# Eight buffers for the experts' inner activations, and a newly annealed order of all steps, in a two-layer decoder kernel

## The chip, the cores and the metric

One Trainium2 chip, all 8 cores. Every core runs the same program on its own 4 of the 32 sequences (64 tokens of 128 features each). The metric is the device time of one launch in microseconds on the slowest core; lower is better.

## The reference, cut to what matters

```python
x = LN(x + attention_a0(x))             # 16 heads of 8, causal
x = LN(x + cross_attention_c0(x, ctx, mask))
h = square(relu(einsum('td,edh->teh', x, W1)))      # 8 experts, 256 inner units
x = LN(x + einsum('te,teh,ehd->td', combine, h, W2))  # combine: top 2 of 8, zero elsewhere
x = LN(x + gated_retention_r1(x))       # scores times a decay, no softmax
x = LN(x + attention_c1(attention_s1(x), ctx))
g = mean_over_tokens(gate(x))           # 8 numbers for each sequence
mW1, mW2 = W1f + g @ TW1, W2f + g @ TW2 # weights generated for each sequence
x = LN(x + gelu(x @ mW1.T + mb1) @ mW2.T + mb2)
```

All 8 experts are computed for every token; the combination weights are zero for six of them. Everything is float32 but for masks and fillers.

## The kernel before, in words

The 4 sequences of a core are two **streams**, f (number 0) and s (number 1), of 2 sequences (128 tokens) each. A stream has its own tiles and its own four PSUM banks S, T, M and Y, 2 KB wide. Both walk through the same list of steps (`STAGES`): a0, c0, the experts m0, r1, s1, c1, and the last feed-forward f1. Weights are loaded once and shared; some steps that only prepare weights (`SHARED`) exist once and belong to stream f.

**The order is not written by hand.** `work()` gives for each step its pieces (engine, planned ns, the steps it needs, banks taken and given back). `merged()` plays these pieces through in planned time: it takes the piece that can start first or, within `PATIENCE` ns of it, the one with the longest rest of its chain (`rest`), from which stream s is moved by `LAG` and single steps by `JITTER`. `EARLIEST` holds planned arrival times of loads. The result is one fixed list for each engine, and every engine executes its list in order, with semaphore waits ahead of each piece. PE (line 734 on), ACT (1174 on), DVE (1342 on) and GpSimd (1712 on) run these lists. Where the plan leaves PE idle, `fill` puts matmuls on a blank tile in it (L781).

The places that the change and the prediction touch:

- **Loads** (704 to 770): SP issues them one after the other. After the tokens, contexts and masks comes `sq[:, 4:8]` (L716), the four square weights of c0, with the semaphore `loaded_c0`. The steps `kk c0` (keys of the context, L851) and `vv c0` (values of the context, L881 with `vv`) wait on PE for `loaded_c0` and for the context. Steps of a0 don't. The planned arrival, in `EARLIEST`, is 8000 ns for both.
- **a0**: `projk`, `proj` and `projv` (L840, L826, L881), `qk` (L942, with the mask L947; it takes all four banks), a maximum and two subtractions on DVE (L1484, L1489, L1497), `tp` 0 and 1 (transposes, L963), exponentials on ACT (L1262), `ps` (L974), `pv` (L1008), `oproj` (L1021, L1028), `ln1` and `ln2`, `xt` (L1035).
- **Experts**: `w1` of expert b (L1053) writes a bank S or T; ACT applies the relu into `hr` (L1280). For odd b ACT squares it (L1288), for even b GpSimd does (L1792), into `hid[b % 4]`. `w2` (L1066) reads it. A square waits for the `w2` of expert b - 4, since it overwrites its buffer. The four buffers lie in the tile P.
- **r1**: `xt m0` (L1035), `proj r1` (L826 to L832), rotation on DVE and GpSimd, `qk r1` (L942), `pv r1` (L990), `oproj r1`. `kk c1` and `vv c1` (the context's keys and values for c1) have their place near here; the key copy on ACT (L1246) is four instructions.
- **f1**: `g1` and `gcol` make the sequence gates, `mb` the vector `gall` (L1634 to L1646), `gen1` and `gen2` the generated weights on PE (L1108, L1130), added to the base on DVE (L1654, L1664). For sequence 1 of a stream half of the experts are summed aside: ACT scales 4 tiles (`scaled`, L1310) and GpSimd adds them up one after the other (`addw`, L1774). `gen2` 1 on DVE waits for that sum. `u`, `gelu` and `act` are the inner layer (DVE L1671, L1679, L1685; ACT L1315, L1320), `out` (L1155 to L1165) the last product, then `ln1`, `ln2`, `store` (L1325).

```python
            fn(u.hid[:, b % 4, :], u.hr[:, 1, :], ACT.Square).then_inc(s.sem["hid_T"], 1)   # L1288
```

Of the kernel before, what the change touches and what calls it, by code (L numbers as in the profile page):

```python
# [22 lines left out]
ALU = mybir.AluOpType  # L23
ACT = mybir.ActivationFunctionType
# [10 lines left out]
GT = GB * SEQ  # L35
# [85 lines left out]
def work(stage):  # L121
# [74 lines left out]
    if s == "w1":  # L196
        first = on(("w2", b - 4)) if b >= 4 else []
        if b % 2:
            return [("PE", 440, src, "T", ""), ("ACT", 850, first, "", "T")]
        return [("PE", 440, src, "S", ""), ("ACT", 420, on(("w1", b - 2)) if b > 1 else [], "", "S"), ("Pool", 650, first, "", "")]  # L200
# [25 lines left out]
    if s == "act":  # L226
# [7 lines left out]
LAG = -2000  # L234
# [3 lines left out]
JITTER = {(0, ('cols', 'r1', 0)): -32750, (0, ('g1', 'f1', 0)): 26000, (0, ('gen2', 'f1', 1)): 2250, (0, ('kk', 'c0', 0)): -15500,  # L238
# [1641 lines left out]
```

## Time and profile before

| | |
|---|---|
| median of 3 runs | 115.36 us (115.25 to 115.46) |
| the profiled execution's own time | 115.18 us |
| its span on the slowest core, core 4 | 113.1 us (the others 109.9 to 111.9) |
| busy on core 4: PE, DVE, ACT, GpSimd | 101.9, 83.4, 44.9, 34.8 us |
| fillers within PE's time (L781) | 19.0 us in 56 matmuls |
| bytes read from HBM | 10.92 MB |

The span runs from the first to the last instruction; 2.1 us of the own time lie around it. Busy is not bound: PE has 19.0 us of fillers in its 101.9, and the two streams alternate, so that an engine is often busy with one stream while the other waits. What is late has to be read stage by stage.

### The profile page before, as it was taken

Reading aid. Unit: us, or ns where it says so; the run is one execution under the profiler, and the core shown is the slowest. Engines: PE = TensorE matmul, PEld = TensorE weight load, DVE = VectorE, ACT = ScalarE, POOL = GpSimd, SP = SyncE. Lnnn points to the kernel's source line nnn. Section 1 sums busy time; section 2 is a strip of 40 time slices with the busy share of each in tenths; the row PEclk is TensorE's granted clock in tenths of the full one; section 3 lists DMA queues with packets and bytes.
Section 4 is the critical chain, followed back from the end, with each engine's and each line's share of the span. In section 5 each row is a group of like instructions: output and inputs, shape, how many; then the busy total and the mean of one; then the engine's idle time right before and its main releaser. Section 6 shows DMA issues by size and latency. Waiting matters only on the chain.

```text
span 113.1 us, 3322 instructions; the slowest of 8 cores (109.9 to 113.1 us)
## 1 busy us (share of the span) xinstructions
PE 101.9 (90%) x1319; PEld 70.4 (62%) x1319; DVE 83.4 (74%) x234; ACT 44.9 (40%) x118; POOL 34.8 (31%) x58
## 2 busy tenths in 40 slices
PE   5988998999999999999884999998999999989960
PEld 2554674556599999867454756663687645573450
DVE  6639998798757586887871588968946766995871
ACT  2322614253256863278140152551440447474200
POOL 5000596540223534121100450000003308989021
PEclk9999999999999999999997699999999999999998
DMA  3648471763545315634343369985600000000001
GB/s 86 136 101 130 93 177 67 178 192 104 182 146 170 93 44 139 125 64 135 107 88 96 62 159 339 262 210 88 149 0 6 0 0 0 0 6 0 0 0 46
DMA packets 8414, 11.25 MB, mean 99 GB/s; under 512 B 2120, under 2 KB 4432, under 8 KB 8400
## 3 DMA queue, kind: packets, MB, share of 16 engines
q1 hardware_dynamic: 7680, 10.75, 37.1%
q10 hardware_dynamic: 720, 0.30, 1.1%
q8 instruction: 10, 0.16, 0.7%
q14 instruction: 4, 0.03, 0.1%
HBM read 10.92 MB, written 0.13 MB: 98 GB/s over the span
## 4 chain that ended last, share of the span: by engine, by line
PE 61%; DVE 12%; POOL 11%; issue 6%; ACT 6%; POOLq 1%; ACTq 0%; DVEq 0%
PE s_psum L781 8%; POOL f_addw L1774 5%; POOL s_addw L1774 5%; PE s_psum L963 4%; PE f_psum L963 4%; PE s_psum L1053 3%; PE f_psum L1053 3%; PE f_psum L1066 3%; PE s_psum L1066 3%; PE s_psum L942 3%; PE s_psum L974 2%; DVE s_mx L1484 2%; PE f_psum L974 2%; PE f_psum L942 2%; PE f_psum L1008 2%
## 5 line engine op out<-in xcount | busy, mean ns | idle before, releaser
L1784 POOL TENSOR_TENSOR s_rstd<-s_ve,con 128x1 f32<-128x1 f32 x6 | 3.4, 566 | 39.8 <-DVE s_ve L1541 39.8
L781 PE MATMUL s_psum<-blank 128*128 128x512 bf16 x37 | 12.3, 436 | 1.2 <-DVE blank L1688 1.2
L1262 ACT ACTIVATE f_PT<-f_psum 128x512 f32<-128x512 f32 x8 | 4.7, 597 | 7.9 <-PE f_psum L963 7.9
L781 PE MATMUL f_psum<-blank 128*128 128x512 bf16 x19 | 6.7, 393 | 0.0
L1262 ACT ACTIVATE s_PT<-s_psum 128x512 f32<-128x512 f32 x8 | 4.6, 594 | 4.6 <-PE s_psum L963 4.6
L781 PEld LDWEIGHTS s_psum<-blank 128*128 128x128 bf16 x37 | 4.0, 114 | 3.8 <-issue 1.6
L1484 DVE TENSOR_REDUCE s_mx<-s_psum 128x16 f32<-128x1024 f32 x4 | 4.9, 1222 | 1.5 <-PE s_psum L947 1.2
L1730 POOL TENSOR_TENSOR s_xb<-s_x,row 128x128 f32<-128x128 f32 x4 | 1.8, 456 | 11.2 <-DMA row<-in_rows 10.1
L963 PE MATMUL s_psum<-con,s_P 128*128 128x128 f32 x32 | 4.8, 283 | 0.5 <-DVE s_P L1489 0.4
L963 PE MATMUL f_psum<-con,f_P 128*128 128x128 f32 x32 | 5.0, 285 | 0.2
L1053 PE MATMUL f_psum<-f_xT,w_sb 128*128 128x128 f32 x32 | 4.9, 281 | 0.0
L1280 ACT ACTIVATE f_K<-f_psum 128x256 f32<-128x256 f32 x8 | 3.0, 379 | 4.6 <-PE f_psum L1053 4.6
L1484 DVE TENSOR_REDUCE f_mx<-f_psum 128x16 f32<-128x1024 f32 x4 | 4.9, 1215 | 0.0
L1784 POOL TENSOR_TENSOR f_rstd<-f_ve,con 128x1 f32<-128x1 f32 x6 | 3.3, 552 | 4.9 <-DVE f_ve L1541 4.9
L1066 PE MATMUL f_psum<-w_sb,f_P 128*128 128x128 f32 x32 | 4.8, 277 | 0.0
L1066 PE MATMUL s_psum<-w_sb,s_P 128*128 128x128 f32 x32 | 4.7, 275 | 0.0
L963 PEld LDWEIGHTS s_psum<-con,s_P 128*128 128x128 f32 x32 | 3.4, 140 | 2.0 <-DVE s_P L1489 1.3
L1053 PE MATMUL s_psum<-s_xT,w_sb 128*128 128x128 f32 x32 | 4.6, 281 | 0.0
L1774 POOL TENSOR_TENSOR f_addw<-f_scaled,f_addw 128x512 f32<-128x512 f32 x3 | 4.4, 1459 | 0.4
L1504 DVE RECIPROCAL f_rz<-f_psum 128x128 f32<-128x128 f32 x4 | 3.8, 956 | 0.9 <-PE f_psum L974 0.8
L1066 PEld LDWEIGHTS f_psum<-w_sb,f_P 128*128 128x128 f32 x32 | 4.1, 192 | 0.2 <-ACT f_P L1288 0.2
L963 PEld LDWEIGHTS f_psum<-con,f_P 128*128 128x128 f32 x32 | 3.4, 141 | 1.4 <-issue 0.5
(379 smaller groups left out, 277.6 us busy)
## 6 DMA issues: line engine op xcount, KB each, us to landing
w_sb<-in_moe_w SPq DMA_DIRECT2D x8, 256.0 KB, 4.0
tw_sb<-in_ff_tw SPq DMA_DIRECT2D x16, 128.0 KB, 3.9
tw_sb<-in_ff_tw SPq DMA_DIRECT2D x4, 512.0 KB, 5.4
tw_plain<-in_ff_tw SPq DMA_DIRECT2D x4, 256.0 KB, 4.2
sq<-in_squares SPq DMA_DIRECT2D x3, 256.0 KB, 2.7
base<-in_ff_w SPq DMA_DIRECT2D x8, 64.0 KB, 2.4
row<-in_rows SPq DMA_DIRECT2D x1, 388.0 KB, 4.2
sq<-in_squares SPq DMA_DIRECT2D x3, 128.0 KB, 4.8
```

Source lines behind the costliest of these rows:

```text
L781: mm(bank, blank[:, 0:128], blank[:, :], start=True, stop=True)
L942: last = mm(bank[64 * q:64 * q + 64, 0:256].rearrange("p (j k) -> p j k", k=SEQ), u.Q[p, 64 * q:64 * q + 64], (u.Kc if l in CROSS else u.K ...
L963: last = nc.tensor.transpose(s.bank[bank][:, 128 * n:128 * n + 128], u.P[:, b, 128 * n:128 * n + 128], ident)
L974: last = mm(T[32 * g:32 * g + 32, 0:GT], C("ones")[:, 32 * jp:32 * jp + 32], u.PT[:, g % 2, g // 2, jp, :], start=(jp == 0), stop=(jp == 1))
L1053: last = mm(s.bank[bank][:, GT * n:GT * n + GT], w1_sb[:, b, 128 * n:128 * n + 128], X[:, :], start=True, stop=True)
L1066: last = mm(s.bank[bank][:, 128 * t:128 * t + 128], u.hid[:, b % 4, GT * n + 128 * t:GT * n + 128 * t + 128], w2_sb[:, 2 * b + n, :], star ...
L1262: fn(u.PT[:, b, :, :, :].rearrange("p a c q -> p (a c q)"), s.bank[bank][:, :], ACT.Exp, scale=SCALE).then_inc(s.sem["free_" + bank], 1)
L1280: fn(u.hr[:, b % 2, :], s.bank[bank][:, 0:2 * GT], ACT.Relu).then_inc(s.sem["free_" + bank], 1)
L1484: v.tensor_reduce(u.mx[:, :].rearrange("p (n h) -> p n h", n=4), s.psum[:, :, 0:256].rearrange("p n (h k) -> p n h k", k=SEQ), AX.X, ALU.max)\
L1504: v.reciprocal(u.rz[:, :], T[:, 0:GT]).then_inc(s.sem["free_T"], 1)
L1774: tt(u.addw[:, :], u.scaled[:, e, :], u.addw[:, :] if e else base2[:, :], ALU.add).then_inc(s.sem["added"], 1)
L1784: tt(u.rstd[:, :], u.ve[:, :], C("neghalf"), ALU.pow).then_inc(s.sem["rstd"], 1)
```

## The change

1. `hid` has eight buffers: experts 0 to 3 in the tile P as before, 4 to 7 in the tile PT (whose first half later holds generated weights). The waits of the squares for the `w2` of four experts before are gone, on ACT and on GpSimd, and with them the same condition in the plan. The plan's odd `w1` now names the ACT piece's need for the `w1` two before.
2. `LAG` goes from -2000 to 2000, and `JITTER` is a new table. The order of all engines is new.

```diff
     if s == "w1":
-        first = on(("w2", b - 4)) if b >= 4 else []
+        first = []
         if b % 2:
-            return [("PE", 440, src, "T", ""), ("ACT", 850, first, "", "T")]
+            return [("PE", 440, src, "T", ""), ("ACT", 850, first + (on(("w1", b - 2)) if b > 1 else []), "", "T")]
...
-LAG = -2000
+LAG = 2000
...
-JITTER = {(0, ('cols', 'r1', 0)): -32750, (0, ('g1', 'f1', 0)): 26000, (0, ('gen2', 'f1', 1)): 2250, (0, ('kk', 'c0', 0)): -15500,
+JITTER = {(0, ('cols', 'r1', 0)): 4000, (0, ('fuse2', 'c1', 0)): -16000, (0, ('gate', 'r1', 0)): 4500, (0, ('gen1', 'f1', 0)): -2000,
...
+            PT_all = u.PT[:, :, :, :, :].rearrange("p n a b c -> p (n a b c)")
...
-            u.hr, u.hid = K.rearrange("p (e n) -> p e n", e=2), u.P[:, :, :].rearrange("p a (c n) -> p (a c) n", c=2)
+            u.hr = K.rearrange("p (e n) -> p e n", e=2)
+            held = [u.P[:, :, :].rearrange("p a n -> p (a n)"), PT_all]
+            u.hid = [held[e // 4][:, 2 * GT * (e % 4):2 * GT * (e % 4) + 2 * GT] for e in range(E0)]
...
-                            if due := w.same_kind(s, "full_M", ("w2", l, b, k), 4):
-                                act.wait_ge(s.sem["full_M"], due.count)
-                            fn(u.hid[:, b % 4, :], u.hr[:, 1, :], ACT.Square).then_inc(s.sem["hid_T"], 1)
+                            fn(u.hid[b], u.hr[:, 1, :], ACT.Square).then_inc(s.sem["hid_T"], 1)
...
-                        if due := w.same_kind(s, "full_Y", ("w2", l, b, k), 4):
-                            pool.wait_ge(s.sem["full_Y"], due.count)
-                        tt(u.hid[:, b % 4, :], u.hr[:, 0, :], u.hr[:, 0, :], ALU.mult).then_inc(s.sem["hid_S"], 1)
+                        tt(u.hid[b], u.hr[:, 0, :], u.hr[:, 0, :], ALU.mult).then_inc(s.sem["hid_S"], 1)
```

The lists that `merged()` makes of it, where the prediction speaks of them (the list of SP, the loads, is the same):

```
PE, start        before: f.projk f.proj f.qk s.projk s.proj s.projv s.qk f.tp0 f.tp1 f.projv f.ps s.tp0 s.tp1 f.pv s.ps s.pv
                         f.oproj s.kk(c0) s.oproj s.vv(c0) f.vv(c0) f.kk(c0) s.xt s.proj(c0) f.xt s.qk(c0)
                 after:  f.projk f.proj f.qk s.projv s.projk s.proj s.vv(c0) f.tp0 s.qk f.tp1 f.projv f.ps s.tp0 f.pv f.kk(c0)
                         s.tp1 f.oproj s.ps s.pv f.vv(c0) f.xt s.oproj f.proj(c0) s.kk(c0) f.qk(c0)
PE, experts      before: s leads from w1 0 on; the last four w2 are f.w2 4 to 7
                 after:  f leads; the last five w2 are s.w2 3 to 7
PE, around r1    before: s.xt f.kk(c1) s.projv s.proj f.xt s.vv(c1) f.projv s.kk(c1) f.proj f.vv(c1) s.qk f.cols f.qk s.gate s.pv f.gate f.pv s.oproj f.oproj
                 after:  f.xt s.kk(c1) f.proj f.projv s.vv(c1) f.gate s.xt s.projv s.proj f.qk s.gate f.fuse1 s.qk f.pv f.kk(c1) s.pv f.oproj s.oproj
PE, f1           before: s.xt s.g1 s.split s.gcol f.xt f.g1 s.mb s.gen1(1) s.gen1(0) f.gcol f.split s.gen2(1) f.mb ...
                 after:  f.xt s.oproj f.g1 f.split f.gcol s.xt s.g1 f.gen1(1) f.mb s.gcol f.gen1(0) s.split f.gen2(1) s.gen1(1) s.mb ...
GpSimd, f1       before: the four additions of s, then those of f;  after: those of f, then those of s
DVE, end         before: s.u s.gen2(1) s.gelu f.u s.act f.gen2(1) f.gelu s.gen2(0) f.act f.gen2(0) s.ln1 f.ln1 s.ln2 f.ln2
                 after:  f.u f.gen2(1) s.u f.gelu s.gelu f.gen2(0) f.act s.act s.gen2(0) s.gen2(1) f.ln1 s.ln1 f.ln2 s.ln2
```

## Rows read from the trace of the kernel before

**Rows 1.** The profile page, part 1, core 4: busy time of each engine.

```profile
PE 101.9 (90%) x1319; PEld 70.4 (62%) x1319; DVE 83.4 (74%) x234; ACT 44.9 (40%) x118; POOL 34.8 (31%) x58
```

**Rows 2.** Busy time by stretch, experts, core 4; behind the engines: clock, DMA, GB/s.

```profile
31.00:47.00 16.00, 16.00 (x167) 15.55 (x166) 11.17 (x51) 9.38 (x28) 5.54 (x10) 1.00 0.41 118
```

**Rows 3.** Timeline, GpSimd's additions of f1: start us, us, engine, line, what.

```profile
94.52 4.12 POOL L1774 TENSOR_TENSOR s_addw<-s_scaled,s_addw 128x512 f32<-128x512 f32 x3
...
100.01 4.67 POOL L1774 TENSOR_TENSOR f_addw<-f_scaled,f_addw 128x512 f32<-128x512 f32 x3
```

**Rows 4.** Timeline, after the last addition, core 4.

```profile
104.78 0.69 DVE L1664 TENSOR_TENSOR f_mW<-f_psum,f_addw 128x512 f32<-128x512 f32 x1 [1.24 <-POOL f_addw L1774]
...
108.14 1.07 PE L1165 MATMUL f_psum<-f_mW,f_K 128*64 128x128 f32 x16
...
111.07 0.35 ACTq L1325 DMA_DIRECT2D out_dram<-f_x  x1
```

**Rows 5.** Line L716, load of c0's weights, core 4: issue, us to landing.

```profile
L716 SPq DMA_DIRECT2D sq<-in_squares x1: 432/432/432, 5.4 to 5.4; - x1
...
DMA to landing us min/median/max: 7.3/7.3/7.3
```

**Rows 6.** The same line on core 2.

```profile
L716 SPq DMA_DIRECT2D sq<-in_squares x1: 432/432/432, 5.6 to 5.6; - x1
...
DMA to landing us min/median/max: 4.4/4.4/4.4
```

**Rows 7.** The same line on core 3.

```profile
L716 SPq DMA_DIRECT2D sq<-in_squares x1: 429/429/429, 5.8 to 5.8; - x1
...
DMA to landing us min/median/max: 7.7/7.7/7.7
```

**Rows 8.** Timeline, start, core 4: second score product, first transposes.

```profile
8.86 0.69 PE L942 MATMUL s_psum<-s_K,s_Q 32*64 32x256 f32 x16 [0.81 <-ACT s_V L1237]
...
10.17 1.23 PE L963 MATMUL f_psum<-con,f_P 128*128 128x128 f32 x8
```

**Rows 9.** Timelines, first transposes on core 2, then on core 3.

```profile
9.63 1.23 PE L963 MATMUL f_psum<-con,f_P 128*128 128x128 f32 x8
...
10.22 1.23 PE L963 MATMUL f_psum<-con,f_P 128*128 128x128 f32 x8
```

**Rows 10.** Busy time by stretch around a pause of PE, core 4; columns as in rows 2.

```profile
59.00:60.00 1.00, 0.00 (x0) 0.00 (x0) 0.29 (x1) 0.06 (x1) 0.00 (x0) 1.00 0.46 131
...
61.00:62.00 1.00, 1.00 (x42) 0.83 (x23) 0.29 (x1) 0.00 (x0) 0.00 (x0) 0.51 0.10 25
```

**Rows 11.** Chain that ended last, core 4: start us, us, what.

```profile
58.97 1.82 issue
...
92.30 0.73 ACT s_scaled L1310
```

**Rows 12.** Chain that ended last, core 0.

```profile
58.66 1.28 issue
...
90.59 0.73 ACT s_scaled L1310
```

**Rows 13.** Waits, longest in total first: GpSimd's squares of stream f.

```profile
POOL f_P L1792 <- ACT f_K L1280: 5.0, 3, 1.8
```

**Rows 14.** Timeline, last expert, core 4.

```profile
47.12 0.52 PEld L1066 LDWEIGHTS f_psum<-w_sb,f_P 128*128 128x128 f32 x4 [0.23 <-ACT f_P L1288]
```

**Rows 15.** Timeline, from the experts into r1, stream s leading.

```profile
47.79 0.33 PE L1035 MATMUL s_psum<-con,s_x 128*128 128x128 f32 x1
...
53.70 0.69 PE L942 MATMUL s_psum<-s_K,s_Q 32*64 32x256 f32 x16 [0.26 <-ACT s_Kc L1246]
...
57.12 0.86 PE L990 MATMUL s_psum<-s_PT,s_Vr 64*32 64x64 f32 x64
```

**Rows 16.** Timeline, start of f1, core 4.

```profile
86.58 0.33 PE L1035 MATMUL s_psum<-con,s_x 128*128 128x128 f32 x1
...
90.91 1.92 PE L1108 MATMUL s_psum<-tw_sb,s_gpair 128*32 128x512 f32 x16
```

More of the change, by code:

```diff
@@ L1065, in emit @@
                             for n in range(2):
-                                last = mm(s.bank[bank][:, 128 * t:128 * t + 128], u.hid[:, b % 4, GT * n + 128 * t:GT * n + 128 * t + 128],
+                                last = mm(s.bank[bank][:, 128 * t:128 * t + 128], u.hid[b][:, GT * n + 128 * t:GT * n + 128 * t + 128],
                                           w2_sb[:, 2 * b + n, :], start=(n == 0), stop=(n == 1))
```

24 rows, old and new, of the table JITTER are left out of this document.

## The prediction

> **What bounds the kernel now.** I read the page first. PE is busy for 90% of core 4's span and DVE for 74% [rows 1], but 19.0 us of PE's time are fillers, so neither is a bound from end to end. The busy time by stretch shows where one is: in the experts PE is busy in 16.00 of 16.00 us, at full clock [rows 2]. There the end moves only with the start and with PE's work. The timeline of f1 shows another bound. GpSimd makes eight additions one behind the other; three of stream s take 4.12 us and the last three of stream f 4.67 us, ending at 104.68 [rows 3]. All that is left waits for that end: DVE adds the sum at 104.78, the last product of f starts at 108.14, and the store of f goes out at 111.07 [rows 4]. So the time is roughly: when the leading stream has its gates, plus eight additions, plus 6.39 us (111.07 - 104.68). Between start and f1 the streams alternate, and what counts is how soon the leading one comes through.
>
> A measurement of this kernel tells about 0.2% (0.23 us) from no change. The profiled execution took 115.18 us, 0.18 below the median; I sum against 115.18.
>
> **The start.** PE's list now has vv(c0) of s ahead of the first transposes of f and of the second score product. That step waits for the load of c0's weights. On core 4 the load is issued at 5.4 and lands 7.3 us later [rows 5], at 12.75; the plan has it at 8.0. On core 2 it lands at 10.0 [rows 6], on core 3 at 13.5 [rows 7]. Before, PE made the second score product at 8.86 and the first transposes at 10.17 [rows 8], and vv(c0) long after the landing. Now everything behind it in PE's list waits too: f's transposes, s's score product, and through these the exponentials on ACT and the maximum of s on DVE. With 0.5 us for vv(c0) and its handing on, f's transposes start at 12.75 + 0.5 = 13.3 instead of 10.17: **+3.1 us**. The same sum gives 10.0 + 0.5 - 9.63 = +0.9 on core 2 and 13.5 + 0.5 - 10.22 = +3.8 on core 3 [rows 9]; these are the ends of my range for it. What could hide it? DVE takes f's maximum earlier, since s.projk is now behind it, but f's transposes are held by PE and gain nothing. The keys and values of c0 that are brought forward fill PE's gaps, but after the wait the stream's next pieces go PE, ACT, DVE by turns, and there was hardly a DVE gap to give back. So I let it pass on in full.
>
> **The clock.** Before, PE was through with the projections at 8.05, 0.81 us ahead of the score product [rows 8]. Now it would stand from about 8.1 to 12.75, 4.6 us (1.9 and 5.4 us on cores 2 and 3). The trace shows a shorter pause: in the second from 59.0 to 60.0 PE did nothing, and from 61.0 the granted clock is 0.51, the level of 1.2 GHz [rows 10]. Its price comes from two cores. On core 4 the pause of 1.82 us ends at 60.79 and the scaling for the additions starts at 92.30, 31.51 us later [rows 11]; on core 0 a pause of 1.28 us ends at 59.94 and the same piece starts at 90.59, 30.65 us later [rows 12]. The fallen clock costs the difference, **+0.9 us** (0, if it doesn't fall, to 1.8, twice that, for a stage whose chain is denser in PE). I take it as falling on the slowest core, since the pause is over twice the one that did it.
>
> **The buffers.** A square of expert b + 4 no longer waits for w2 of b. The waits show none of that kind: GpSimd's squares waited 5.0 us for ACT's relu and for nothing else of note [rows 13], and PE, which bounds the stage, waited for a square once, 0.23 us [rows 14]. **-0.2 us**, between 0 and -0.6 (three such waits, if the old order hid some). The cover is PE's work of the other stream. The dropped waits were on ACT and GpSimd, which are not full there. The tile PT is free: c0's products have read it before, and r1 writes it after the last w2. The named need of an odd w1 for the one before costs nothing, as ACT's list is in order anyway.
>
> **Around r1.** Before, s.xt ran at 47.79 and s's score product at 53.70, at the last held 0.26 us by the key copy on ACT; s.pv came at 57.12, 9.33 us behind xt [rows 15]. Now f leads, its proj comes at once behind xt, kk(c1) of f and its copy of four ACT pieces go behind f.pv, and f.oproj no longer stands behind the other stream's gate. ACT then has this copy, fuse2 and the copy of vv(c1) ahead of xT of f, which is just hidden by the layer norm. I take **-0.6 us** (from -1.3, nearly the whole 5.91 us from xt to scores shortened as DVE's part allows, to +1.0, if the copies on ACT are not hidden). The moves of cols, fuse1, prep and natural carry small pieces past gaps: 0. GpSimd's list only swaps streams elsewhere, and SP's list is the same.
>
> **The start of f1.** Before, s.xt at 86.58 led to the scaling at 92.30, 5.7 us. Now f.mb stands behind f.gcol, s.g1 and one half of gen1, half of 1.92 us [rows 16], but no longer behind f.xt and f.g1. **+0.4 us** (-0.5 to +1.0, a half gen1 whole).
>
> **The end.** Before, DVE stood at gen2(1) of f until the sum came, with f's gelu behind it. This is why 6.39 us were left: a gelu, a tanh, a product and one more addition of 0.69 us each came after the sum. Now the last sum is that of s, and gen2(1) of s is DVE's last piece ahead of the layer norms. After the sum remain 0.1 us of wait, 0.69 us for the addition, and from the last product to the store 111.07 - 108.14 = 2.93 us: 3.7 us. That is 6.39 - 3.7 = -2.7 us, if DVE gets there in time. During the four additions of s it has eight pieces of 0.69 us, 5.5 us and what they wait for ACT, against some 6 us of additions, so it comes about even. Against it stands what rows 3 show: three additions took 4.12 us beside few DVE pieces and 4.67 us beside s's gelu and act. The second group now has the gelu and act of both streams beside it, so I add one such difference, 0.5 us: **-2.2 us** (-2.7 to -0.5, if DVE is late by most of a gelu chain).
>
> The Trainium skill (GPSIMD Engine Reference, "Key points") says that GpSimd shares its SBUF interfaces with DVE and contends with DVE instructions that have two SBUF inputs, as gelu and act have. By that rule only such pieces cost, four beside the second group instead of two, which is the half microsecond again; if every DVE piece cost, it would be 1 us.
>
> **The sum.** 3.1 + 0.9 - 0.2 - 0.6 + 0.4 - 2.2 = +1.4 us on 115.18: **116.6 us**.
>
> **The rivals.**
>
> 1. *The start is made good.* The wait on c0's weights stays, but the leading stream, with PE's c0 work done early and DVE's maximum taken earlier, catches up half of it, or the slowest core is one whose load lands by 11. For it: core 2 has its load at 10.0, and the plan is better everywhere else. Against it: DVE has nothing to do in the pause, and its pieces are then all still to come. Start and clock together would be +2.0 or less instead of +4.0; with the rest as above 115.18 + 2.0 - 2.6 = 114.6 us at most, and 112.6 with no wait at all. It decides for faster from a start cost under 2.4 us. Chance 0.31.
> 2. *The clock stays up.* On core 0 a pause of 1.28 us left the clock alone; fillers run right before and soon after the new pause. Then 115.7 us, about +0.5. Chance 0.20, of which 0.09 within 0.2%. The Trainium skill (TensorE: Matmul & The Clock Gate, "HAM oscillation — how this bites in real kernels") has PE throttled after a wait for a transfer; by that rule this rival falls and the forecast stands.
> 3. *The end gains little.* DVE comes late to gen2(1) of s, because the gelus of both streams and their tanhs on ACT now stand between f.gen2(1) and it; the layer norms of both streams wait for that one piece. At -0.5 instead of -2.2 the time is 118.3 us. It decides when the eight pieces and their waits on ACT outlast the additions by 1.7 us. Chance 0.13.
> 4. *The buffers do more than the waits show*, or the change doesn't do what it says at the experts: -0.6 or 0 instead of -0.2, 116.2 or 116.8 us. It can't turn the sign, and is counted in the forecast.
>
> **The numbers.** The forecast has 0.36: 116.6, with its own range 115.9 to 117.6. Faster by over 0.2%: rival 1 and a small part of the others, 0.32. Within 0.2%: 0.10. Slower: 0.58. The range takes in most of rival 1 (down to 113.8), rival 2 and most of rival 3 (up to 118.3), and leaves out a start without a wait, and the worst end.
>
> **What the profile would show.** Right: PE idle ahead of L881 of stream s until the load lands, f's first transposes near 13.3, a granted clock near 0.5 after it; PE full in the experts, for the same 15 to 16 us, only later; f's additions before s's, the store some 3.7 us after the last addition. Wrong: f's transposes before 11 on most cores; the experts starting less than 2 us later than before; DVE still in gelu or act when the last addition ends.

## The result, and the profile after

The changed kernel takes **120.02 us** (median of 4 executions, 119.34 to 120.61) beside 115.38 us for the kernel before on the same chip: a ratio of 1.040, 95% interval 1.033 to 1.047. It is slower. The forecast had the sign and said 116.6 us; its range ended at 118.3. Some executions of any kernel here run with the clock of one die's cores lowered: the medians below are over all executions of a run, the ratios over the undisturbed ones alone.

The profiled execution took 119.34 us, the lowest of the four; its slowest core is core 0. The numbers of lines differ: PE's and ACT's are 5 higher than before, DVE's and GpSimd's 3. First the spans and the granted clock of all cores.

```profile
core 0: 117.1 us, clock 0.969
core 1: 112.1 us, clock 0.997
core 2: 116.7 us, clock 0.971
...
core 6: 117.0 us, clock 0.966
core 7: 115.0 us, clock 0.985
```

The cores differ by 5 us, and the slow ones are those with the low clock. The page of core 0 says the same in other views: part 1, the clock by slice, the chain that ended last (its head), and one group.

```profile
PE 99.6 (85%) x1305; PEld 69.6 (59%) x1318; DVE 84.3 (72%) x234; ACT 45.1 (39%) x118; POOL 34.2 (29%) x58
...
PEclk9998559999999999999999999999999999999999
...
L886 PE MATMUL s_psum<-sq,s_ctxT 128*64 128x64 f32 x16 | 1.1, 281 | 5.2 <-DMA sq<-in_squares 5.2
```

PE is busy for 99.6 us instead of 101.9 and the span is longer: 85% instead of 90 [rows 1]. The timeline of core 0's start shows the wait that the forecast named (last column: idle before, and what ended it):

```profile
7.25 0.39 PE L831 MATMUL s_psum<-s_yT,sq 128*128 128x128 f32 x2
12.81 0.70 PE L886 MATMUL s_psum<-sq,s_ctxT 128*64 128x64 f32 x8 [5.17 <-DMA sq<-in_squares]
13.84 1.06 PE L968 MATMUL f_psum<-con,f_P 128*128 128x128 f32 x4 [0.33 <-issue]
```

The load was issued at 5.4 and landed 7.3 us later, as on core 4 before [rows 5]. Behind the wait the busy time by stretch has this (the column after the engines is the clock):

```profile
10.00:11.00 1.00, 0.00 (x0) 0.00 (x0) 0.48 (x3) 0.00 (x0) 0.00 (x0) 0.97 0.72 126
11.00:12.00 1.00, 0.00 (x0) 0.00 (x0) 0.00 (x0) 0.00 (x0) 0.37 (x1) 0.50 0.95 209
...
17.00:18.00 1.00, 1.00 (x12) 0.67 (x10) 1.00 (x1) 0.16 (x1) 0.00 (x0) 0.61 0.53 193
```

PE idle in full, the clock at 0.50 (the 1.2 GHz level) from 11, and not up again until the stretch from 17.

**Where the time went.** The leading stream (s before, f after) passes the layer norm's transposition, the step xt, at the end of a0, c0, the experts, r1 and c1. The starts of these pieces cut each timeline in stages. This is core 4 before and core 0 after, the slowest of each:

| from, to | before | after | change | forecast |
|---|---|---|---|---|
| first transposes | 10.17 | 13.84 | +3.67 | +3.1 |
| to xt(a0) | 9.12 | 10.37 | +1.25 | +0.9 (clock) |
| to xt(c0) | 11.55 | 13.46 | +1.91 | 0 |
| to xt(m0), the experts | 16.95 | 16.61 | -0.34 | -0.2 |
| to xt(r1) | 16.98 | 13.84 | -3.14 | -0.6 |
| to xt(c1) | 21.81 | 21.52 | -0.29 | 0 |
| to ACT's first scaling | 5.72 | 6.72 | +1.00 | +0.4 |
| to the end of the last addition | 12.38 | 12.13 | -0.25 | +0.5 (in the end's term) |
| to the store | 6.39 | 6.59 | +0.20 | -2.7 |

The changes sum to +4.0 us, and the times of the two profiled executions differ by 119.34 - 115.18 = 4.16 (the medians by 4.64). Four rows were not foreseen: c0, the pause that went from r1, the size of f1's start, and the end. From c0 on, every core after has these intervals within 0.04 us, so they are of the order and not of the core.

**c0.** DVE's timeline of core 1 after, where the clock stayed up; f's xt(a0) is at 19.19.

```profile
20.99 0.29 DVE L1535 BATCH_NORM_STATS2 s_st<-s_psum 128x6 f32<-128x128 f32 x1
21.31 0.18 DVE L1540 BATCH_NORM_AGGREGATE s_mv<-s_st 128x2 f32<-128x6 f32 x1
21.53 0.15 DVE L1544 TENSOR_SCALAR s_ve<-s_mv 128x1 f32<-128x1 f32 x1
21.61 0.69 DVE L1420 TENSOR_TENSOR s_Kc<-s_psum,s_km 128x512 f32<-128x512 f32 x1
22.35 0.41 DVE L1550 TENSOR_SCALAR s_x<-s_psum,s_mv,s_rstd 128x128 f32<-128x128 f32 x1
22.68 1.22 DVE L1487 TENSOR_REDUCE f_mx<-f_psum 128x16 f32<-128x1024 f32 x1
```

f's maximum starts 3.49 us behind xt(a0) without having waited for PE; before it was 2.87 (21.93 - 19.06 on core 1), after a wait of 0.54 us for PE. In between stand the layer norm of s and its key product: s is 3.6 us behind the lead now, where it was 1.0 behind, so its pieces fall into the lead's way. More of the same follows (s's maximum, then PE's transposes of s and a filler ahead of f's output projection), to 1.9 us in all. The runs on c0 below take apart how much of this the early order costs.

**The pause in r1.** The 1.82 us in which PE waited for nothing in f.pv(r1) [rows 11], and the clock that it cost [rows 10], are gone on all cores: xt(m0) to xt(r1) is 13.83 to 13.84 everywhere. Before it was 14.07 on core 1, which had no such pause, 14.1 on core 3 and 15.1 to 17.0 on the six others. So 0.24 us came from the order and 2.9 from the pause.

**The end.** DVE on core 0 after; s's last addition ends at 108.49.

```profile
100.26 1.31 DVE L1642 TENSOR_TENSOR s_gtb<-s_gall,tb_sb 128x16 f32<-128x16 f32 x4
...
105.48 0.69 DVE L1674 SCALAR_TENSOR_TENSOR s_P<-s_psum,s_mb 128x512 f32<-128x512 f32 x1 [0.95 <-PE s_psum L1148]
106.09 1.25 DVE L1682 SCALAR_TENSOR_TENSOR f_K<-f_K,f_P 128x512 f32<-128x512 f32 x1
107.27 1.77 DVE L1682 SCALAR_TENSOR_TENSOR s_K<-s_K,s_P 128x512 f32<-128x512 f32 x1
108.96 0.68 DVE L1667 TENSOR_TENSOR f_mW<-f_psum,base 128x512 f32<-128x512 f32 x1
...
111.36 0.68 DVE L1667 TENSOR_TENSOR s_mW<-s_psum,s_addw 128x512 f32<-128x512 f32 x1
```

The piece that takes s's sum starts at 111.36, 2.87 us behind it, and DVE has no gap from 105.48 on: DVE is what ends the kernel, not GpSimd. Two pieces of the same shape as those of 0.68 take 1.25 and 1.77. From the start of s's additions (102.67) to that last piece DVE runs ten pieces, not eight, and waits 0.95 us once for PE.

### The profile page after: what moved, and what is told of

The parts are those of the page before. It is cut to its first block, busy times and chain, and to the rows that moved or that the text cites. A ratio compares the mean times of both kernels' runs of the same rounds, so it can differ in the third digit from the quotient of the medians.

```text
span 117.1 us, 3300 instructions; the slowest of 8 cores (112.1 to 117.1 us)
## 1 busy us (share of the span) xinstructions
PE 99.6 (85%) x1305; PEld 69.6 (59%) x1318; DVE 84.3 (72%) x234; ACT 45.1 (39%) x118; POOL 34.2 (29%) x58
## 4 chain that ended last, share of the span: by engine, by line
PE 57%; DVE 18%; issue 8%; DMA 6%; SPq 4%; ACT 3%; POOL 2%; POOLq 1%; DVEq 0%
DMA sq<-in_squares 6%; PE s_psum L968 4%; PE f_psum L968 4%; PE f_psum L1058 3%; PE s_psum L1071 3%; PE f_psum L1071 3%; PE s_psum L1058 3%; PE f_psum L786 3%; PE f_psum L979 2%; PE s_psum L947 2%; DVE f_mx L1487 2%; PE s_psum L979 2%; ACT f_PT L1267 2%; PE f_psum L1013 2%; PE s_psum L1148 2%
## 5 line engine op out<-in xcount | busy, mean ns | idle before, releaser
L786 PE MATMUL s_psum<-blank 128*128 128x512 bf16 x23 | 8.4, 454 | 1.3 <-DVE blank L1691 1.2
L968 PEld LDWEIGHTS f_psum<-con,f_P 128*128 128x128 f32 x32 | 4.3, 162 | 2.7 <-DVE f_P L1492 2.0
L886 PE MATMUL s_psum<-sq,s_ctxT 128*64 128x64 f32 x16 | 1.1, 281 | 5.2 <-DMA sq<-in_squares 5.2
L1733 POOL TENSOR_TENSOR f_xb<-f_x,row 128x128 f32<-128x128 f32 x4 | 1.8, 453 | 10.9 <-DMA row<-in_rows 9.5
L786 PEld LDWEIGHTS s_psum<-blank 128*128 128x128 bf16 x26 | 2.7, 115 | 3.7 <-issue 2.1
L1285 ACT ACTIVATE s_K<-s_psum 128x256 f32<-128x256 f32 x8 | 3.0, 380 | 4.6 <-PE s_psum L1058 4.6
L1507 DVE RECIPROCAL s_rz<-s_psum 128x128 f32<-128x128 f32 x4 | 3.8, 955 | 1.1 <-PE s_psum L979 1.1
L1058 PEld LDWEIGHTS f_psum<-f_xT,w_sb 128*128 128x128 f32 x32 | 4.1, 191 | 0.6 <-DMA base<-in_ff_w 0.6
L1777 POOL TENSOR_TENSOR s_addw<-s_scaled,s_addw 128x512 f32<-128x512 f32 x3 | 4.1, 1372 | 0.4
L1058 PEld LDWEIGHTS s_psum<-s_xT,w_sb 128*128 128x128 f32 x32 | 4.2, 192 | 0.0
```

The lines of the kernel that those rows point to most:

```text
L786: mm(bank, blank[:, 0:128], blank[:, :], start=True, stop=True)
L968: last = nc.tensor.transpose(s.bank[bank][:, 128 * n:128 * n + 128], u.P[:, b, 128 * n:128 * n + 128], ident)
L1058: last = mm(s.bank[bank][:, GT * n:GT * n + GT], w1_sb[:, b, 128 * n:128 * n + 128], X[:, :], start=True, stop=True)
L1285: fn(u.hr[:, b % 2, :], s.bank[bank][:, 0:2 * GT], ACT.Relu).then_inc(s.sem["free_" + bank], 1)
L1507: v.reciprocal(u.rz[:, :], T[:, 0:GT]).then_inc(s.sem["free_T"], 1)
L1777: tt(u.addw[:, :], u.scaled[:, e, :], u.addw[:, :] if e else base2[:, :], ALU.add).then_inc(s.sem["added"], 1)
```

## The experiments

Stage intervals below are of the profiled executions. The pieces are moved by a small function on each engine's list; in a diff, a piece moved "ahead" of or "behind" another reads so. Where more than vv(c0) is moved, the fillers are also placed anew, by playing the new lists through in planned time.

**The wait at the start.** Two kernels take it away in different ways. One moves vv(c0) of s to where its weights have landed:

```diff
+        moved(order, ("PE", "all"), vv, behind=(0, ("oproj", "a0", 0, 0)))
+        moved(order, ("ACT",), vv, behind=(1, ("tp", "a0", 1, 0)))
```

> The changed kernel, but vv(c0) of stream s goes on PE behind f's oproj of a0 and on ACT behind the second exponential of s, so that no piece of a0 stands behind the load of c0's weights. If the wait for that load and the clock that falls after it cost what the profile of the changed kernel suggests (first transposes 13.84 instead of 10.17, and 10.37 instead of 9.12 us from them to the leading stream's xt, together 4.9 us on the slowest core), the time is 115.0 to 115.6 us and PE idles nowhere near the start for over 1.5 us. If the late start would be there anyway (the rest of the new order holds the first stage back), it stays above 118 us.

Its first transposes start at 8.63 to 9.55 on the eight cores, xt(a0) 9.0 to 9.7 later, and all stages to r1 are as after. Its four executions took 113.83 to 117.31 us, median 116.03, where I had expected 115.0 to 115.6. Three of the four don't count for a ratio, so this run has none and is read by its stages.

The other leaves the order alone and has the load issued earlier:

```diff
             sp.dma_start(sq[:, 2:4, :], squares[:, 2:4, :]).then_inc(loaded_vo0, 16)
+            sp.dma_start(sq[:, 4:8, :], squares[:, 4:8, :]).then_inc(loaded_c0, 16)
...
-            sp.dma_start(sq[:, 4:8, :], squares[:, 4:8, :]).then_inc(loaded_c0, 16)
```

> The kernel after, its order untouched, with the transfer of the four c0 squares issued fourth in SyncE's list instead of eleventh (1.0 instead of 5.5 us or so after the first). Theory (what PE waits for at vv(c0) of s is this landing, 4.3 to 7.6 us behind its issue): the wait goes to a few tenths at most, f's first transposes start at 9.0 to 9.9 instead of 10.4 to 14.2, TensorE's clock stays up through the start on all cores, the transfers behind it land up to 0.5 us later, and the kernel takes 115.0 to 116.5 as with vv(c0) moved. Rival 1 (the transfers share bandwidth, and the later ones of ctxT and the masks are late in turn): the start wins only 1 to 2 us, 117.5 to 119. Rival 2 (the wait is really for s's ctxT or for PE's own list): no change, 119.5 to 120.5.

115.42 us, a ratio of 0.999 (0.993 to 1.004). The timeline of its core 0:

```profile
7.53 0.39 PE L831 MATMUL s_psum<-s_yT,sq 128*128 128x128 f32 x2
8.85 0.45 PE L886 MATMUL s_psum<-sq,s_ctxT 128*64 128x64 f32 x8 [0.94 <-DMA s_ctxT<-in_ctxT]
9.46 0.60 PE L968 MATMUL f_psum<-con,f_P 128*128 128x128 f32 x4 [0.16 <-issue]
```

What is left of the wait is 0.94 us, and for another transfer. First transposes at 9.33 to 9.69 on all cores, and from there to xt(a0) 8.79 to 8.80 on all. One line of SyncE's list takes 4.6 us off the kernel (120.02 to 115.42): the wait on this transfer, and the clock lost behind it, are settled. On core 0 the two stages at the start are 6.0 us shorter; 2.2 of this is lost again in c1 (23.70 us instead of 21.52), by a pause that comes up below.

**The clock.** Fillers keep PE busy ahead of the wait, which stays:

```diff
+                            if stage == ("vv", "c0", 0, 0) and who:
...
+                                keep_busy(Y, 14)
                             if l == "c0":
                                 pe.wait_ge(loaded_c0, 16)
```

> The changed kernel with 14 more matmuls on the blank tile ahead of PE's wait for the load of c0's weights, so that PE is idle there for 3 us less; the wait itself stays. If the fallen clock costs 0.9 to 1.3 us by itself, the time is 118.7 to 119.1 us and no core shows a granted clock of 0.5 behind the wait; if it costs nothing, since that stage goes PE, ACT and DVE by turns, 120.0 us.

119.86 us, a ratio of 1.036 (1.031 to 1.041). On core 0 a filler train of 3.2 us ends at 11.16, 1.24 us ahead of vv(c0), the granted clock is 1.00 at every stretch from 7 to 15, and from the first transposes to xt(a0) it takes 8.81 us, as with the load early; so on seven cores. On core 7 the load landed 10.3 us behind its issue, PE still stood for long, and it took 10.38. So the fall costs 10.37 - 8.81 = 1.56 us on core 0 (1.05 to 2.10 over the seven cores of after that have it); the change's order by itself gives 0.3 back here. I had expected 118.7 to 119.1 us. The kernel's time hardly moved: in the profiled execution it is set by core 7, the one with the latest landing, which the fillers don't help.

**Buffers and order apart.** The kernel before with the eight buffers, and the kernel after with the old four:

```diff
-            u.hr, u.hid = K.rearrange("p (e n) -> p e n", e=2), u.P[:, :, :].rearrange("p a (c n) -> p (a c) n", c=2)
+            u.hid = [held[e // 4][:, 2 * GT * (e % 4):2 * GT * (e % 4) + 2 * GT] for e in range(E0)]
```

> The kernel before, order and all, with the eight buffers and without the squares' waits for w2. By the waits of its profile this is worth 0 to 0.2 us: 115.2 to 115.4 us. If the buffers by themselves are what frees the experts, 114.5 us or less.

> The changed kernel, order and all, with the old four buffers and the squares' waits for w2. If the buffers matter little, 120.0 to 120.4 us, and the experts take as long as in the changed kernel within 0.3 us (16.61 us from the leading stream's xt of c0 to that of m0). If the new order lives on the buffers, over 121 us.

Buffers alone: 115.11 us, a ratio of 0.995 (0.990 to 0.999). Order alone: 121.29 us, 1.047 (1.042 to 1.053). In the experts' stage the buffers do nothing: 16.94 to 16.95 on all cores with the old order and either number of buffers, 16.60 to 16.62 with the new order and either. The 0.34 us is the order's. By the profiles, what is left in the first ratio may be luck with the pause in r1 (14.1 to 15.7 us from xt(m0) to xt(r1)), and in the second luck with the landing (first transposes as late as 16.36).

**The start of f1.** f.mb goes ahead of the half gen1(1) on PE and DVE, with vv(c0) moved as in the first run:

```diff
+        moved(order, ("PE", "DVE"), f.mb(f1), ahead=f.gen1(f1, 1))
```

> The kernel after with vv(c0) of s moved, and with f.mb ahead of f.gen1(1) on PE and DVE in f1. Theory (of the 1.0 us that the start of f1 lost, gen1(1) ahead of mb is most): from f's xt(c1) to f's first scaled product 6.72 us falls to 5.7 to 5.9, the additions start 0.9 earlier; the end moves by 0 to 0.9, nearer to 0 if DVE bounds the tail. Rival: PE's 1.9 us gap is not of this order, and the interval stays 6.7.

113.56 us, a ratio of 0.989 (0.979 to 0.998). The way to ACT's scaling, in this run (f's xt at 83.54):

```profile
87.87 1.06 PE L1177 MATMUL f_psum<-tw_sb,f_gpair 128*32 128x512 f32 x8
...
89.18 0.17 DVE L1713 SCALAR_TENSOR_TENSOR f_mb<-f_gall,b1h 128x8 f32<-128x8 f32 x1
89.26 2.56 ACT L1377 ACTIVATE f_scaled<-tw_plain,f_gall 128x512 f32<-128x512 f32 x4 [1.26 <-DVE f_gall L1710]
```

89.26 - 83.54 = 5.72 us, as before the change. And from xt(c1) to the last store it now takes 24.46 us instead of 25.44: the end moved by all of it.

**The end.** With vv(c0) moved, GpSimd's last three additions of stream s are made on one column of 512; the rest of these sums is left out.

```diff
-                            tt(u.addw[:, :], u.scaled[:, e, :], u.addw[:, :] if e else base2[:, :], ALU.add).then_inc(s.sem["added"], 1)
+                            n = 1 if who and e else HID1
+                            tt(u.addw[:, 0:n], u.scaled[:, e, 0:n], (u.addw if e else base2)[:, 0:n], ALU.add).then_inc(s.sem["added"], 1)
```

> The kernel after with vv(c0) of s moved, and with the last three of the four additions of stream s on GpSimd made on 1 of 512 columns (they are left out but for that column, so s's weights lack three of four terms). Theory (the end is bound by DVE, whose pieces that read two SBUF operands are slowed beside GpSimd's additions): f_K and s_K of the gating products fall from 1.25 and 1.77 us to 0.7 each where s's additions were, the last store comes 1.6 us or more earlier (about 111.2 to 109.6), and DVE has no idle time behind s's last addition. Rival (the price of the additions falls on GpSimd, as I predicted, and the end is bound by the addition's own landing): DVE's pieces keep their 1.25 to 1.77 us, and the end comes earlier by what s's gen2(1) waited for, which the profile shows as idle time of DVE released by GpSimd; where that is zero, the end doesn't move.

114.20 us, a ratio of 0.993 (0.988 to 0.998). DVE on core 0:

```profile
96.43 0.87 DVE L1661 SCALAR_TENSOR_TENSOR s_mb<-s_gall,b1h 128x8 f32<-128x8 f32 x1
...
100.66 0.68 DVE L1694 SCALAR_TENSOR_TENSOR f_K<-f_K,f_P 128x512 f32<-128x512 f32 x1
101.43 0.69 DVE L1694 SCALAR_TENSOR_TENSOR s_K<-s_K,s_P 128x512 f32<-128x512 f32 x1
...
104.51 0.69 DVE L1679 TENSOR_TENSOR s_mW<-s_psum,s_addw 128x512 f32<-128x512 f32 x1
```

1.25 and 1.77 us have become 0.68 and 0.69, and DVE has no idle time behind s's last addition in the run with vv(c0) moved: the first theory, on both counts. s_mb, still beside f's additions, keeps its 0.87. The last piece of DVE came 1.4 us earlier (20.29 us behind xt(c1) instead of 21.72), but the store only 0.6 (24.85 us instead of 25.44), since PE then needs its own time for the output products. I had expected 1.6 at the store. So of the 2.87 us by which DVE was late about half is the slowed pieces; the rest is the two pieces more and the wait for PE.

**The pause.** In the runs whose start was mended, a pause of the same kind came back, in f.qk(c1). With vv(c0) moved, on core 1:

```profile
76.50 0.66 PE L959 MATMUL f_psum<-f_Kc,f_Q 32*64 32x256 f32 x8 [1.86 <-issue]
```

On six cores of that run xt(r1) to xt(c1) took 22.0 to 24.9 us instead of 21.5, and on three with the load early 22.7 to 24.2. The order is that of after, where no core pauses; only the place of the same instructions against the weight transfers is different. SyncE's last four issues go from 69.4 to 78.0 here and from 70.7 to 75.8 on core 0 of after, whose lead reaches f.qk(c1) near 80. An early lead alone doesn't make the pause: on core 1 of after it comes to f.qk(c1) at 74.7, with issues up to 75.1, and doesn't stop. So I took transfers away from the old pause. The kernel before, with one wait more in SyncE's list, which holds the ninth of the sixteen transfers of the generated weights' tables, and all behind it, until f's output projection in r1 is done:

```diff
+                        if (e, n, a) == (2, 0, 0):
+                            sp.wait_ge(streams[0].sem["full_M"], streams[0].tally.after("full_M", ("oproj", "r1", 0, 0)))
                         on = turn()
```

> The kernel before, with SyncE holding the ninth of the sixteen transfers of the generated weights' tables until PE has ended f's output projection in r1, so that none but those under way moves while PE runs the 128 short matmuls of the two pvs. Theory (the pause of 1.3 to 2.9 us in f.pv(r1), put down to issue, is PE's instructions arriving late beside those transfers): the pause is gone or under 0.3 us on all cores, xt(m0) to xt(r1) is 14.1 instead of 15.1 to 17.0, the clock isn't lost there, the kernel takes 113.5 to 114.0; a pause may come back later, since the transfers still wanted then move later (in c1, as with vv(c0) moved). Rival (the pause lies in PE's order itself, and exchanging the streams removed it): the pause stays at 1 to 3 us in f.pv(r1).

113.44 us, a ratio of 0.986 (0.978 to 0.995): 1.7 us by one wait, with an interval from 0.6 to 2.5. PE on its core 4, then the stretch around it (last two columns: share of the DMA engines, GB/s):

```profile
58.20 0.43 PE L992 MATMUL f_psum<-f_PT,f_Vr 64*32 64x64 f32 x24
59.09 0.66 PE L992 MATMUL f_psum<-f_PT,f_Vr 64*32 64x64 f32 x40 [0.46 <-issue]
```

```profile
57.00:58.00 1.00, 1.00 (x66) 0.79 (x45) 1.00 (x3) 0.57 (x2) 0.00 (x0) 1.00 0.00 0
58.00:59.00 1.00, 0.48 (x25) 0.27 (x24) 0.55 (x3) 0.63 (x2) 0.00 (x0) 1.00 0.00 0
```

I had expected it to be gone. It isn't: 0.45 to 0.72 us stay, behind the same 24th matmul on all eight cores, with no weights moving, and the interval is 14.8 us on seven of them. What the transfers add is the rest, 0.8 to 1.4 us (1.28 and 1.82 less 0.46) and then the clock.

The half microsecond that is left has a likely source. Cores 1 and 3 of before ran the same 64 matmuls beside transfers in 0.86 us without any pause. The page lists 10 packets of a queue of kind "instruction", 0.16 MB, so instructions come by DMA too, and the DMA view of one microsecond shows where one of them starts: core 4 of before from 57 to 58, core 1 of before from 54 to 55, core 4 of the run with the transfers held from 56 to 57. The last column is a share of 16 engines, so 10.6% of 1 us is 1.7 us on one engine.

```profile
q8 instruction: 1, 0.02, 10.6%
...
q8 instruction: 1, 0.02, 8.8%
...
q8 instruction: 1, 0.02, 6.3%
```

Narrower windows give the times. On the six cores of before that pause, this packet starts at 56.5 to 57.4 and takes 1.0 to 1.7 us, and PE goes on 1.5 to 1.8 us behind its end (core 4: packet until 59.0, PE from 60.78). On cores 1 and 3 it starts at 54.3 and 55.2, is there in time, and nothing stops. The eight cores of the run with the buffers alone divide in the same way, two early packets without a pause and six late ones with it. With the transfers held it starts at 56.4 to 57.2 on all eight cores, takes 0.9 to 1.4 us, and PE goes on 1.3 to 1.5 us behind it. In c1 it is alike: with the load early, the two cores that stop for 1.60 and 2.08 us have their packet at 73.4 and 74.1, one that stops for 0.58 has it at 72.5, and the five that don't stop at 70.2 to 71.5. So the pause goes with a late packet of instructions, and beside transfers the packet and what follows it tend to take longer. This is read from times that agree on all cores of four runs; no run moved the packet alone, and why two cores get it 2 us earlier stays open.

Holding the last four transfers until f.qk(c1) was done, with vv(c0) moved, f.mb first and the squares early:

```diff
+            sp.wait_ge(streams[0].sem["scored"], streams[0].tally.after("scored", ("qk", "c1", 0, 0)))
             for c in range(4):
                 on = turn()
                 sp.dma_start(tw2_plain
...
```

> The run with vv(c0) of s moved and f.mb first, with the transfer of the c0 squares issued early, and with the last four weight transfers held until PE has ended f.qk(c1). Theory (the pause of 0 to 2.1 us in f.qk(c1), and the clock lost behind it, come from PE's instructions arriving late beside these transfers): xt(r1) to xt(c1) is 21.5 on all cores, spans are 109.0 to 109.8 on all cores, 112.7 to 113.1 us. Rival (held transfers land too late for ACT's scaled products, or the pause comes at the next instruction block): the scaled start moves by over 0.5 us or a pause shows elsewhere; 113.5 or more.

> The same program as the run with vv(c0) of s moved, f.mb first, the c0 squares issued early and the last weights held, timed again in five rounds for its interval: 113.0 to 114.2 us, a ratio of 0.985 to 0.991 to the kernel before, if that run's 113.47 of four executions was typical; near 1.00 if it was lucky in its pauses.

The first time 113.47 us, a ratio of 0.986 (0.972 to 1.000), and 21.51 to 21.52 us from xt(r1) to xt(c1) on six of eight cores, 22.2 and 22.3 on two: fewer pauses than the six of vv(c0) moved alone, but as many as the run with f.mb first had without any hold (two of eight, 113.56 us). So it isn't shown that the hold gains anything here. The scaling kept its place, 5.72 us behind xt. Timed again: **113.34 us, a ratio of 0.988 (0.982 to 0.994)**. This version is faster than both kernels; against the one before it gains 1.2%.

**c0 and what lies behind it.** First only c0's own pieces went back to their old relative order, with vv(c0) moved as before:

```diff
+        moved(order, ("PE", "ACT"), f.tp(c0, 0), ahead=f.tp(c0, 1))
+        moved(order, ("PE",), s.tp(c0, 0), behind=f.pv(c0))
+        moved(order, ("PE",), s.tp(c0, 1), behind=f.oproj(c0))
+        moved(order, ("DVE",), s.qs(c0), behind=f.pv(c0))
+        moved(order, ("PE",), cols(r1), behind=s.oproj(c0))
...
```

> The kernel after with vv(c0) of s moved as in the run before, and the pieces of the c0 stage back in the relative order of the kernel before (f's transposes 0 then 1; s's transposes behind f.pv and f.oproj; s.qs behind f.pv; natural behind f.ln1; cols behind s.oproj; s.pv behind f's xt). Theory (the order of this stage costs the lead 1.9 us): from the lead's xt(a0) to its xt(c0) 13.47 us falls to 11.6 to 12.2 (0.6 of it may stay, since s.ln1, s.kk and s.ln2 still stand ahead of f.qk on DVE), and 1.3 to 1.9 us of it come out at the end: against the run with vv(c0) alone, cores without a fallen clock end that much earlier (spans near 109.5 to 110 instead of 111.2). Rival (the work of both streams is bound by DVE in sum, and the order only moves it): the interval shrinks but the experts' stage grows by as much from 16.61, and the spans stay near 111.

115.89 us, a ratio of 1.011 (1.000 to 1.021). c0 took 12.85 us instead of 13.47, the experts 17.82 instead of 16.61: the rival, and my first theory fell. Then all of load, a0 and c0 went back, the streams exchanged, with f.mb first:

```diff
+    other = merged(-2000, JITTER_BEFORE)
+    for e in ("PE", "DVE", "ACT", "Pool"):
+        rows = iter([(w if st[0] in SHARED else 1 - w, st) for w, st in other[e] if at(st)])
+        order[e] = [next(rows) if at(x[1]) else x for x in order[e]]
```

> The kernel after with f.mb ahead of gen1(1), and with all pieces of the load, a0 and c0 stages (and prep and natural) in the relative order of the kernel before, the two streams exchanged; so vv(c0) of s is late as before. Restoring the c0 pieces alone moved 0.6 us out of xt(a0) to xt(c0) and 1.2 into the experts. Theory (the loss from xt(a0) to xt(m0), 30.07 against 28.50 us, was set in a0: the second stream reaches its xt(a0) 3.6 us behind the lead instead of 1.0, and from there the two share DVE and PE): with the a0 order back the lag is 1.0 and xt(a0) to xt(m0) is 28.5 to 28.8, xt(a0) comes 9.1 behind f's first transposes, or whichever are first, spans are near 109 and the kernel takes 112 to 113. Rival (the experts' new order with eight buffers wants a late second stream): 28.5 isn't reached, xt(c0) to xt(m0) stays above 17.5 as in the run with the c0 pieces back.

> The run with the whole early order of before and f.mb first, with the c0 squares issued early and the last four weight transfers held as in the run beside it. By the first theories of both, 9.4 to 9.9 + 9.1 + 28.5 + 13.83 + 21.5 + 24.4 + what lies behind is a span of 107.3 to 108 and 111.0 to 111.8 us; if the early order gives nothing, 112.7 to 113.5.

114.64 us (ratio 0.997, 0.993 to 1.001) and, with loads early and held, 114.19 (0.994, 0.989 to 0.998). Five of eight cores paused in c1 in the first and none in the second (21.5 us on all), the one pair of runs in which the early squares and the hold go with fewer pauses. The follower's lag was 1.0 us again (xt(a0) at 18.96 and 19.98 on core 0), but c0 took 12.86 and the experts 16.71: 29.57, where 28.50 was the old sum. A second thing was in the way, and PE's timeline shows it:

```profile
30.51 0.38 PE L979 MATMUL f_psum<-con,row 128*128 128x1 f32 x2
30.75 0.58 PE L981 MATMUL f_psum<-con,bvn 128*128 128x1 f32 x4
31.20 0.59 PE L870 MATMUL f_psum<-blank 128*128 128x512 bf16 x2
31.82 0.30 PE L1124 MATMUL f_psum<-con,f_x 128*128 128x128 f32 x1
```

f's normalised rows were there at 30.3. But cols(r1), which the change had brought forward from r1, uses f's own bank and had to be copied out by ACT first. With it moved behind s's vv(c1), in two runs that both have f.mb first, the squares early and the last transfers held:

```diff
+        moved(order, ("PE", "ACT"), cols(r1), behind=s.vv(c1))
```

> The run with the whole early order of before, f.mb first, the squares early and the last weights held, and with the shared piece cols(r1) moved out of c0 on PE and ACT to behind s's vv(c1), as late as it was before. Theory (cols takes f's bank T in front of f's own xt(c0); with the early order of before f's normalised rows were there 1.3 us before PE could use the bank): xt(a0) to xt(c0) falls from 12.86 to 11.55, xt(c0) to xt(m0) stays 16.7 to 17.0, xt(m0) to xt(r1) grows by 0.2 to 1.0 where cols now stands, and the kernel takes 112.6 to 113.6. Rival (the c0 and experts stages are bound by both streams' sum): xt(a0) to xt(m0) stays near 29.5.

> The run with vv(c0) of s moved, f.mb first, the squares early and the last weights held (113.5 us), with cols(r1) moved in the same way. Here f's rows were late themselves and cols cost the lead only 0.3 us. Theory: xt(a0) to xt(c0) 13.2 instead of 13.47, the second stream's ps(c0) 0.7 earlier, xt(a0) to xt(m0) 29.5 to 29.9 instead of 30.07, xt(m0) to xt(r1) 13.9 to 14.8; 112.7 to 113.8 us. Rival: r1 pays in full what c0 gains, no change from 113.5.

With the early order of before: c0 11.55 us on all cores, the experts 16.75 on seven, in sum 28.30. With the early order of after and vv(c0) moved: 13.26 and 16.66, in sum 29.92. So with cols out of the way after's early order costs 1.6 us (29.92 - 28.30); cols costs 1.3 where f would be in time (29.57 - 28.30) and 0.15 where f is late anyway (30.07 - 29.92). The two together are 30.07 - 28.30 = 1.77 us; the later order gives 0.20 of it back (28.50 - 28.30), and 1.57 is what after had over before. The early order was put back as a whole. That its harm goes through the follower's lag is the reading of the timeline above; these runs fit it, but none changed the lag alone. But both paid 15.11 us in r1 instead of 13.83, where cols then stood in PE's and ACT's way, and came to 114.57 and 114.84 us (ratios 0.998 and 1.000). Those placements were no gain, and what cols would cost in the gap where the kernel before had it, together with after's r1, wasn't tried.

## Why the prediction came out wrong

- **The start** (+3.1): right in mechanism, +3.67, inside its range's end of +3.8. I summed it on core 4, and the time is that of the worst of eight landings, here core 0's. Rival 1 fell: what the new order gives back is 0.3 us in a0, and not half of the wait.
- **The clock** (+0.9): it fell on seven of eight cores, so rival 2 fell too. The fall costs 1.56 us on core 0, inside my bound of 1.8 (2.10 on core 2 is outside), and +1.25 net.
- **The buffers** (-0.2): 0.0. The gain of the stage, -0.34, is the order's.
- **c0** (no term): this step failed, by 1.9 us, of which 1.57 last through the experts. The sum has nothing between the start and the experts, and "0" for the moves of cols and other small pieces, with no reason but that they pass gaps. I costed the pieces that changed place against others of their stage and not the second stream's lag, which went from 1.0 to 3.6 us in a0; putting the early order back brings 1.6 us, and moving cols 0.15 with the late follower and 1.3 without it.
- **Around r1** (-0.6): -3.14. I took the pause [rows 11] as a thing of the kernel that stays. It went, for -2.9 us: no core of any profiled run with the new order has it in r1. Nothing in the prediction foresaw this. It is luck, and without it the forecast would have missed by 2.9 us more.
- **The start of f1** (+0.4): +1.0, my upper bound. gen1(1) ahead of mb costs its whole length, 1.06 us on PE; I had let more than half of it be won back by what mb no longer waits for.
- **The end** (-2.2): additions and what follows made -0.05 together. This step failed, by 2.2 us, the largest of the errors that made the forecast too low. I had DVE level with the additions at eight pieces of 0.69 us, and charged half a microsecond of contention to GpSimd. GpSimd didn't pay it: the last three additions took 4.40 us, where the last three before took 4.67 [rows 3]. DVE pays: 1.25 and 1.77 us where it has 0.69 by itself, and 1.31 and 0.88 ahead of them. And it has ten pieces there, not eight, and a wait of 0.95 us for PE. It came 2.9 us late to gen2(1) of s; about 1.4 of this went with the additions. That is rival 3 by its outcome, past its point of decision of 1.7 us; I gave it 0.13. Rows of the kernel before had a sign of it, on core 4: one piece without additions beside it, and its twin beside them.

```profile
91.49 0.43 DVE L1639 TENSOR_TENSOR s_gtb<-s_gall,tb_sb 128x16 f32<-128x16 f32 x4
96.00 1.50 DVE L1639 TENSOR_TENSOR f_gtb<-f_gall,tb_sb 128x16 f32<-128x16 f32 x4
```

The two large pieces beside additions there, s's gelu and act, took 0.69 and 0.91 us, so the size of what came was not to be read from them.

The Trainium skill (GPSIMD Engine Reference, "Key points") has the contention for DVE instructions with two SBUF inputs; these runs agree with which pieces it picks, since those that read PSUM stayed at 0.68 us, though one such piece of the kernel before kept its 0.69 beside the additions. Its other rule that I named (TensorE: Matmul & The Clock Gate, "HAM oscillation — how this bites in real kernels") held too: 0.50 behind the wait of 5.17 us.

Measured less forecast, term by term: start +0.6, clock +0.35, c0 +1.9, experts -0.15, r1 -2.55, to c1 -0.3, f1 +0.6, additions and end +2.15. That is +2.6 us on the forecast's +1.4, and makes the +4.0 of the two spans. The range's upper end of 118.3 held rival 3 or the start's worst core, not both with c0 on top.

## What to carry to other kernels

Before work that waits on a transfer is moved forward in an engine's list, compare the landing on the worst core with the new place; often issuing the transfer earlier in its queue is the cheaper mend (one line, 4.6 us here). In a kernel with two alternating streams, watch the follower's lag: work that it does late returns as pieces ahead of the lead's on the shared engines. Before pieces are laid beside another engine's, look in the trace for the same piece with and without that neighbour: the price may fall on the engine that you took as free. And a pause "for nothing" in a dense run of short matmuls can be instructions that come late beside transfers: look at the instruction queue, and try to hold the transfers that have time. It gained 1.7 us in r1; in c1 a gain wasn't shown.

## What the runs showed of the hardware

- PE stood at one place of its list for 0.72 to 1.82 us beside weight transfers, on the six cores of eight whose fifth instruction packet started at 56.5 us or later, and not at all on the two where it started by 55.2. With the transfers held it stood 0.45 to 0.72 us on all eight; 1.7 us of the kernel before hung on it.
- Beside GpSimd's 128x512 additions, a DVE piece with both inputs in SBUF went from 0.69 to between 0.69 and 1.77 us (2.6 times at most), four of 128x16 from 0.43 to 1.31 and 1.50, and one of 128x8 from 0.17 to 0.88. GpSimd's additions went from 1.28 to 1.46 us at most (means of three, from the run with the eight buffers alone).
- One and the same early load landed 4.3 to 7.6 us behind its issue on the eight cores in one execution, and 10.3 us behind it on a core of another run.
